# A fused cross-attention and mixture-of-experts kernel: order of the expert steps, writer of the ones columns, last steps and head of TensorE's queue changed

### What does this kernel compute?

```python
# x: (4, 512, 128), context: (4, 77, 128), 16 heads of 8, 8 experts, hidden 176
def xattn(x, ctx):
    q = (x @ w_q + b_q).reshape(B, S, 16, 8)
    k, v = split(ctx @ w_kv + b_kv)
    logits = einsum('bshd,bzhd->bhsz', q, k) - triu(ones(S, Z)) * 1e12
    out = einsum('bhsz,bzhd->bshd', softmax(logits), v).reshape(B, S, 128)
    return out @ w_out + b_out

def expert(x, w1, b1, w3, b3, w2, b2):
    return silu((x @ w1 + b1) * (x @ w3 + b3)) @ w2 + b2

def ffn(x):
    scores = softmax(x @ gate_w.T)
    _, idx = top_k(scores + gate_b, 2)          # two experts of eight for each token
    y = sum of scores[idx] * expert_idx(x)
    return y + shared_expert(x)                 # a ninth expert that all tokens pass

x = x + xattn(layernorm(x), ctx)
x = x + ffn(layernorm(x))
```

### What was edited?

Shared step 1 moves ahead of the first pair, so that two shared steps stand in front of eight pairs, and block 1 is transposed at the top of step 0. GpSimd scatters one pair instead of two ahead of the sends of batch 3. The ones columns of all four batches are written by one ScalarE instruction in place of two VectorE copies, the second of which stood in attention tile 3. TensorE gets nine products of a constant tile with itself ahead of its first product and two more between `turn_x(0)` and `queries(0)`. At the end `down(26)` comes ahead of `turn_h(27)` on TensorE, and `final(1)` ahead of the last `move_y` on VectorE.

```diff
--- before.py
+++ after.py
@@ -53,7 +53,7 @@
     return [(kind, s) for s in range(first, end)]
 
 
-SEQ = steps("shared", 0, 1) + steps("pair", 0, NLS) + steps("shared", 1, 2) + steps("pair", NLS, FIRST_LATE) \
+SEQ = steps("shared", 0, 2) + steps("pair", 0, FIRST_LATE) \
     + steps("shared", 2, 3) + steps("pair", FIRST_LATE, NSB) + steps("shared", 3, NSH)
 NSTEP = len(SEQ)
 
@@ -117,6 +117,7 @@
         stats1, mv1, veps1, rstd1 = sb("stats1", NI * 6), sb("mv1", NI * 2), sb("veps1", NI), sb("rstd1", NI)
         stats2, mv2, veps2, rstd2 = sb("stats2", NI * 6), sb("mv2", NI * 2), sb("veps2", NI), sb("rstd2", NI)
         nmr2, mhalf, act_first = sb("nmr2", NI), sb("mhalf", NT), sb("act_first", NT)
+        filler = sb("filler", P)
         xn1, xt = sb("xn1", S), sb("xt", S)
         q_hi, q_lo = ([sb(f"q_{n}{i}", S, f32r) for i in range(2)] for n in ("hi", "lo"))
         lg = [sb(f"lg{i}", HZP) for i in range(2)]
@@ -201,6 +202,7 @@
 
         x0_in, x_in, kv_in, attn_in, wo_in = sem("x0_in"), sem("x_in"), sem("kv_in"), sem("attn_in"), sem("wo_in")
         gw_in, w2_in, dead_in, fill_in = sem("gw_in"), sem("w2_in"), sem("dead_in"), sem("fill_in")
+        filler_ready = sem("filler_ready")
         pads, up_folded, gw_folded = sem("pads"), sem("up_folded"), sem("gw_folded")
         rank_consts = sem("rank_consts")
         k_proj, k_bias, k_split, kb_ready, kb_lo0 = (sem(n) for n in ("k_proj", "k_bias", "k_split", "kb_ready", "kb_lo0"))
@@ -483,10 +485,9 @@
             rstd2_step(3)
             send(2, range(1, NT))
             second_copy(3)
-            for s in range(2):
-                scatter(s)
+            scatter(0)
             send(3, range(NT))
-            for s in range(2, NSB):
+            for s in range(1, NSB):
                 scatter(s)
 
         @block.scalar
@@ -576,6 +577,10 @@
             move_xt(0)
             q_upper(0)
             place_values()
+            act.wait_ge(attn_in, 32)
+            act.wait_ge(vw_zero_rest, 1)
+            act.activation(vw[:, :].rearrange("p (b n v) -> p b n v", b=B, v=VC)[:, :, :, HD],
+                           cst[:, C_ZM:C_ZM + NZC * HEADS].unsqueeze(1).broadcast_to([P, B, NZC * HEADS]), ACT.Copy).then_inc(ones_ready, 1)
             for i in range(NI + 2):
                 b, t = divmod(i, NT)
                 if 1 <= i <= NI:
@@ -601,7 +606,7 @@
                     router_exp(b - 2)
             move_block(0)
             for j in range(NSTEP + 1):
-                if 0 < j < NSTEP - 1:
+                if j + 1 < NSTEP:
                     move_block(j + 1)
                 if j == 0:
                     move_aot(B - 1)
@@ -613,8 +618,6 @@
                     move_ht(j - 1)
                 if j < NSTEP:
                     tanh_step(j)
-                if j == 0:
-                    move_block(1)
                 if j == 2:
                     move_x2(B - 1)
                 if j == 1:
@@ -878,14 +881,7 @@
                 dve.wait_ge(fin_a, b + 1)
                 dve.tensor_tensor(mine, mine, zl[b][:, :, 1, :], ALU.add).then_inc(fin_ready, 1)
 
-            def unit_columns(batches):
-                n = len(batches)
-                if batches[0] > 0:
-                    dve.wait_ge(vw_zero_rest, 1)
-                dst = vw[:, :].rearrange("p (b n v) -> p b n v", b=B, v=VC)[:, batches[0]:batches[-1] + 1, :, HD]
-                dve.tensor_copy(dst, cst[:, C_ZM:C_ZM + NZC * HEADS].unsqueeze(1).broadcast_to([P, n, NZC * HEADS])) \
-                    .then_inc(ones_ready, 1)
-
+            dve.memset(filler[:, :], 1.0).then_inc(filler_ready, 1)
             dve.memset(vw[:, 0:NZC * VW_W], 0.0).then_inc(vw_zero, 1)
             dve.wait_ge(x0_in, 16)
             stats1_step(0)
@@ -900,8 +896,6 @@
             dve.tensor_tensor(kb_lo[0][:, :].rearrange("p (h z) -> p h z", h=GH),
                               k_lo[:, 0:Z].bitcast(f32).unsqueeze(1).broadcast_to([P, GH, Z]),
                               cst[:, C_HM:C_HM + GH].unsqueeze(2).broadcast_to([P, GH, Z]), ALU.mult).then_inc(kb_lo0, 1)
-            dve.wait_ge(vw_zero, 1)
-            unit_columns(range(1))
             q_lower(0)
             dve.wait_ge(x_in, 16)
             stats1_step(1)
@@ -939,8 +933,6 @@
                     carry_step(b - 2)
                 if t == 3 and b >= 2:
                     places(b - 2)
-                if i == 3:
-                    unit_columns(range(1, B))
                 if i in (1, 4):
                     stats1_step(2 if i == 1 else 3)
                     ln1(2 if i == 1 else 3)
@@ -974,6 +966,8 @@
                 if j == 1:
                     shift2(B - 1)
                     block_counts(1)
+                if j == NSTEP + 1:
+                    final(1)
                 if j >= 2 and j != 4:
                     move_y(j - 2)
                 if j == 2:
@@ -989,7 +983,7 @@
                     block_rows(2)
                 if j == NSTEP:
                     final(0)
-            for b in range(1, B):
+            for b in range(2, B):
                 final(b)
 
         @block.tensor
@@ -1068,7 +1062,6 @@
                     pe.wait_ge(ones_ready, 1)
                 if i == NT:
                     pe.wait_ge(vw_rest_in, 16 * len(PIECES))
-                    pe.wait_ge(ones_ready, 2)
                 if i >= 1:
                     pe.wait_ge(ao_ready, i)
                 o = (i % 2) * VW_W
@@ -1206,12 +1199,19 @@
                 wm = w2m_sb[HS:P, c1] if kind == "shared" else w2_up[s % RING][HS:P, :]
                 pe.matmul(y1, hm[HS:P, :], wm, start=False, stop=True).then_inc(y_ready, 1)
 
+            def idle_products(n):
+                for _ in range(n):
+                    pe.matmul(ps_t[:, BANK:BANK + P], filler[:, :], filler[:, :], start=True, stop=True)
+
+            pe.wait_ge(filler_ready, 1)
+            idle_products(9)
             pe.wait_ge(kv_in, 48)
             pe.matmul(ps_t[:, 0:B * Z], wkv_sb[:, 0:D], ctx_sb[:, :], start=True, stop=True).then_inc(k_proj, 1)
             for b in range(B):
                 last = pe.matmul(ps_m[0:Z, b * D:(b + 1) * D], ctx_sb[:, b * Z:(b + 1) * Z], wkv_sb[:, D:2 * D], start=True, stop=True)
             last.then_inc(vp_ready, 1)
             turn_x(0)
+            idle_products(2)
             queries(0)
             for i in range(NI + 2):
                 b, t = divmod(i, NT)
@@ -1255,17 +1255,17 @@
                     up(j)
                 if j == 0:
                     project(B - 1)
-                    pick(1)
-                    turn_block(1)
+                if j == NSTEP:
+                    down(j - 2)
                 if 1 <= j <= NSTEP:
                     turn_h(j - 1)
-                if j >= 2:
+                if j >= 2 and j != NSTEP:
                     down(j - 2)
                 if j == 2:
                     turn_x2(B - 1)
                 if j == 4:
                     rank_tokens(B - 1)
-                if 0 < j < NSTEP - 1:
+                if j + 1 < NSTEP:
                     pick(j + 1)
```

### What does the profiler show before the change?

How to read it: one execution, slowest core, us unless ns; L and a number is a source line. 1 busy time by engine, 2 the same in 40 slices (tenths; PEclk the granted TensorE clock), 3 DMA queues, 4 the chain that set the end, 5 groups by cost and what they waited for, 6 DMA issues and landing times.

```text
span 219.7 us, 4226 instructions
## 1 busy us (share of the span) xinstructions
PE 175.9 (80%) x1309; PEld 141.8 (65%) x1309; DVE 154.7 (70%) x396; ACT 108.9 (50%) x216; POOL 116.6 (53%) x138
## 2 busy tenths in 40 slices
PE   0752999899799969976984777888699999999940
PEld 0612798688689859875873455566477777777630
DVE  4699789978988997899688058867435555555575
ACT  2312764674766465637403273455466666666510
POOL 2599770501793137622675740577776566666100
PEclk9999999999999979999799589999999999999997
DMA  6500101039831001100112410435434343211384
GB/s 153 186 3 3 15 8 8 7 58 408 353 107 41 26 19 48 53 0 4 37 49 68 130 40 0 111 97 140 109 110 118 85 115 106 67 48 52 104 339 155
DMA packets 18857, 19.68 MB, mean 90 GB/s; under 512 B 8211, under 2 KB 15251, under 8 KB 18564
## 3 DMA queue, kind: packets, MB, share of 16 engines
q1 hardware_dynamic: 15857, 14.10, 22.0%
q0 software_dynamic: 2304, 4.79, 6.0%
q10 hardware_dynamic: 675, 0.54, 0.7%
HBM read 13.42 MB, written 6.91 MB: 93 GB/s over the span
## 4 chain that ended last, share of the span: by engine, by line
PE 42%; DVE 25%; issue 9%; POOL 8%; DMA 6%; ACT 6%; SPq 2%; POOLq 0%; DVEq 0%; ACTq 0%
PE ps_lg L1180 11%; DVE lg L671 6%; DVE mx L665 5%; PE ps_m L1079 5%; PE ps_t L1059 4%; POOL xs L416 4%; PE ps_t L1205 3%; PE ps_lg L1157 3%; PE ps_m L1190 3%; POOL xs L418 3%; DMA xs<-xpb,idx_b 2%; PE ps_x L1017 2%; PE ps_lg L1046 2%; DMA w_up<-w2m 2%; DVE lg L661 2%
## 5 line engine op out<-in xcount | busy, mean ns | idle before, releaser
L1079 PEld LDWEIGHTS ps_m<-vw,pt 128*128 128x128 f32 x320 | 37.8, 193 | 2.6 <-issue 1.9
L1180 PE MATMUL ps_lg<-w_up_sb,xbt 128*128 (+1 forms) x112 | 39.5, 477 | 0.0
L1079 PE MATMUL ps_m<-vw,pt 128*128 128x99 f32 (+1 forms) x320 | 38.7, 276 | 0.9 <-DVE x_all L680 0.8
L425 POOL DMA_INDIRECT zs<-vw,x_all x28 | 26.9, 959 | 18.4 <-DVE vw L870 12.6
L1059 PE MATMUL ps_t<-cst,lg 128*128 128x128 f32 x160 | 26.6, 304 | 8.0 <-ACT lg L517 4.8
L848 DVE TENSOR_TENSOR lg<-ps_lg,lg 128x352 f32<-128x352 f32 x28 | 14.6, 523 | 25.6 <-ACT lg L556 25.6
L517 ACT ACTIVATE lg<-lg 128x1232 f32<-128x1232 f32 x16 | 19.6, 1228 | 22.2 <-DVE lg L671 22.2
L525 ACT ACTIVATE pt<-ps_t 128x512 f32<-128x512 f32 (+1 forms) x48 | 23.6, 520 | 13.2 <-PE ps_t L1059 13.0
L1059 PEld LDWEIGHTS ps_t<-cst,lg 128*128 128x128 f32 x160 | 20.1, 157 | 11.8 <-ACT lg L517 6.7
L856 DVE SCALAR_TENSOR_TENSOR h_sb<-lg 128x352 f32<-128x352 f32 x28 | 14.7, 525 | 15.2 <-ACT lg L568 14.6
L556 ACT ACTIVATE lg<-ps_lg 128x352 f32<-128x352 f32 x28 | 13.0, 463 | 22.2 <-PE ps_lg L1180 22.2
(11 more groups left out here) (179 smaller groups left out, 354.7 us busy)
## 6 DMA issues: line engine op xcount, KB each, us to landing
vw<-zs SPq DMA_DIRECT2D x4, 512.0 KB, 5.6
x_all<-xs SPq DMA_DIRECT2D x28, 66.0 KB, 2.0
w_up_sb<-w_up SPq DMA_DIRECT2D x1, 1584.0 KB, 6.6
up_last_sb<-up_last SPq DMA_DIRECT2D x1, 1584.0 KB, 9.9
pt<-xs SPq DMA_DIRECT2D x12, 66.0 KB
x_all<-x SPq DMA_DIRECT2D x1, 768.0 KB, 6.3
w_up<-w2m SPq DMA_DIRECT2D x20, 32.0 KB, 2.3
w2a_sb<-w2a SPq DMA_DIRECT2D x1, 576.0 KB
```

The costliest lines, as they stand in the source:

```text
L425: pool.indirect_dma_start(zs, bass.IndirectOffsetOnAxis(ap=xblk[k][:, i * ROW + P:i * ROW + P + 1].bitcast(u32), axis=0), yo[k][:, i * D:( ...
L1079: last = pe.matmul(ps_m[:, o + w0:o + w1], tile_of(pt[i % 2], c), vw[:, v0 + w0:v0 + w1], start=(c == 0), stop=(c == NZC - 1))
L1180: last = pe.matmul(dst, tile_of(xbt[j % 2], i), w_up_sb[:, cols], start=True, stop=True)
```

### What were the times without the change?

| | before |
|---|---|
| median of three executions | 221.84 us (221.68 to 222.98) |
| the profiled execution: its own time, its span | 221.47 us, 219.7 us |
| busy: TensorE, VectorE, GpSimd, ScalarE | 175.9, 154.7, 116.6, 108.9 us |

### What was expected?

The span was taken as a chain through TensorE and VectorE; gains of 1.8, 0.9, 1.6 and 1.1 us sum to 5.4 us, 216.4 us, set at 216.8 us for absorption by other waits, range 214.4 to 219.4.

### What happened to the run time?

Faster: a run takes 1.0% less time than it did.

| | before | after |
|---|---|---|
| median of 18 executions of each | 222.0 us (219.43 to 223.86) | 221.44 us (217.12 to 224.5) |
| the profiled execution: its own time, its span | 221.47, 219.7 us | 217.12, 215.3 us |
| busy: TensorE, VectorE, GpSimd, ScalarE | 175.9, 154.7, 116.6, 108.9 us | 177.4, 151.4, 119.4, 110.2 us |

The measured ratio is 0.9895, 95% interval 0.9854 to 0.9935: 1.05% faster, about 2.3 us of 222.0. The ratio leaves out executions that are over 1.5% above the fastest of their kernel; the medians of all 18 differ by 0.56 us only. The execution with the trace was the fastest of the 18, so the trace shows what the change can bring, and not yet what it brings as a rule. The profiled execution of before was an ordinary one: the fastest of before took 219.43 us, 2.3 us more than the fastest of the changed kernel.

What follows compares the result with a forecast made beforehand.

Steps and rivals of the forecast that it cites:

- the head: Start of the kernel: fillers raise TensorE's speed for the query product and the products ahead of it, 1.8 us.
- the end: Last expert steps: step 26's down products no longer wait for step 27's gate, about 1.1 us of VectorE's 1.30 us idle.
- The ones copy of tile 3: Attention tile 3: VectorE's 0.96 us copy on the chain moves into ScalarE's idle time, 0.9 us.
- Both together: The fillers' 1.8 us at the start and the ones copy's 0.9 us, 2.7 us at the first expert step.
- The order of the steps: Start of the expert steps: with a shared step as step 1 only pair 0's load stands ahead, 1.6 us counted.

### Why was the forecast right in direction and wrong in size?

Forecast was 216.8 us, 5.0 us faster; measured was a ratio of 0.9895 (0.9854 to 0.9935), about 2.3 us (1.4 to 3.2). **The main cause of the shortfall is that two parts of the sum met a second wait close behind the one that the change took away: the head with the ones copy, forecast at 2.7 us, was worth 1.43 us behind attention tile 6, and the end, forecast at 1.1 us, was worth nothing. With 1.6 us from the new order of the steps that leaves about 3.0 us even in the fastest execution of the changed kernel (217.12 us).** That execution is 4.35 us ahead of the profiled one of before, but 1.25 us of it arose between tiles 7 and 15, where the execution of before had a stretch at 1.2 GHz and this one had none; the fastest executions of the two kernels, 217.12 and 219.43 us, are 2.3 us apart.

The medians of all executions differ by 0.56 us only, and where a trace shows what takes the rest, it is mostly TensorE's speed. Two ordinary executions of the changed kernel (221.46 and 221.22 us) ended 4.35 and 4.1 us behind its fastest one. In both a low-clock stretch at tile 8 made 20 value products take 3.2 to 3.3 us in place of 2.39 and cost 1.7 us, and one at tile 12 cost 1.6 us, as it does in the profiled execution of before; a low clock in the head that lasted to 26 us and beyond, in one of them after a late rise, cost 0.5 and 1.9 us by tile 7. With 31 more filler products in TensorE's pauses of the last attention tiles and in one wait for a load, the changed kernel's median was 219.22 us in place of 221.44 and its spread 2.5 us in place of 7.4; the same products in the kernel before changed nothing (222.48 us, ratio 1.0004). These were six executions against 18 earlier ones, and the intervals of their ratios to the kernel before overlap (0.9813 to 0.992, 0.9854 to 0.9935); so the traces show what the stretches cost, and the executions with more fillers support it without settling it.

Point by point:

- *The head, 1.8 us, from fillers that bring TensorE's speed up before the query product.* The speed rose as forecast and the first tile came 1.96 us earlier in the fastest execution. It needed the ones columns off VectorE too, which the forecast did not see: with the fillers alone the first tile gained 0.78 us, since VectorE was inside its 3.54 us ones copy, and the kernel took the time of before (ratio 0.9998). Nor can the times show what the fillers bring: the changed kernel without them took as long as with them (ratios 0.9902 and 0.9895 to the kernel before). Nor is the rise of speed certain: in one ordinary execution the key and value products still ran at half speed, and the first tile was 0.28 us earlier than before.
- *The ones copy of tile 3, 0.9 us.* Failed: the lead was 2.15 us at tile 3 and 2.22 us at tile 4, behind it. In the changed kernel without the fillers, where the head brought 0.17 us, tiles 3 and 4 led by 0.26 and 0.32 us. The copy was on the chain of waits, but with it gone VectorE waited for TensorE at the same place, 0.33 us for the value products and 0.27 us for the logits. A duration on a chain says what ended last, not by how much.
- *Both together, 2.7 us at the first expert step.* Failed: at tile 7 the lead was 1.43 us. Tile 4's value products wait for SyncE's copies of the values, 25 of them issued one by one over 21.3 us, and start 1.26 to 1.27 us behind the last issue in the traces of the kernel before, the changed kernel, and the changed kernel without fillers alike. Only the earlier start of the copies, 1.46 us, passed that point. The forecast had no term for these copies. In the two ordinary executions TensorE itself came later to this place (1.95 and 1.55 us behind the last issue), so there the copies were not what held it.
- *The order of the steps, 1.6 us.* Right: from tile 15 to step 1 the lead grew by 1.6 us in the fastest execution, and the two ordinary ones won 1.8 and 2.0 us there on the kernel before. With the new order put alone into the kernel before, it won 1.9 us there too; 1.3 us of that went again in two low-clock stretches of its trace, and its time, a ratio of 0.9962 (0.9923 to 1.0001), is not clear of the kernel before.
- *The end, 1.1 us.* Failed: VectorE still idled 1.30 us ahead of step 26's result. The forecast read the one wait that the change removes, for step 27's gate on TensorE. But the down products also wait until VectorE has emptied their PSUM bank, and VectorE does that behind the same gate: in both traces they start 1.00 us after the gate does.
- *The time as one number.* The forecast added rows of a single trace and took its clock for the kernel's. What a change saves in one execution stands beside a spread of 3 to 7 us between executions of the same kernel.

Behind this stands what the Trainium skill says ("TensorE: Matmul & The Clock Gate", Part 1): "the default state is throttled, and activity releases the throttle", and the point of release differs between runs of one kernel. The traces agree: the same first product took 0.79 us in one execution and 1.39 us in another, with the same nine fillers ahead of it.

Not settled: why the same pauses of 0.98 and 0.61 us at tile 8 end full speed in some executions and not in others; and whether the kernel before has such stretches at tile 8 in some executions, since none of its traces, nor those of its variants, shows one there, while three of the six traces of the changed kernel and its variants do. Not tested are the ones columns and the order of the last steps each by itself.

### What carries over to other kernels?

Before a duration on the chain is counted as a gain, look for the next arrival at the same place: another wait of the same instruction (a bank to be emptied, a long row of small copies in a queue) stood less than a microsecond behind in three places of this kernel. When TensorE works with pauses, take several traces, or at least the spread of the times, before a change of 1% is read off one of them; the fastest trace shows what is possible, an ordinary one where it is lost. Filler products are to be tried in the pauses behind which a trace shows slow products: here they took 2.2 us off the median of one version and nothing off the other, and those at the head were no gain by themselves.

### What did the runs show of the hardware?

- VectorE's ones copy took 3.54 us for 160 columns in the head, while GpSimd cleared another part of the same tile (3.69 us), and 1.04 us for 480 columns in tile 3; the slow copy ended 0.16 us behind GpSimd's instruction. On ScalarE all 640 columns took 1.36 us. This agrees with the Trainium skill ("SBUF — State Buffer", Who interferes with whom): a copy on VectorE can need the port pair that it shares with GpSimd, and then one waits for the other. By the same section ScalarE waits for none; no run here shows that, as ScalarE's instruction came when GpSimd's clearing was over.
- A late load and the clock added up. A load that ended 1.4 us later, in a wait of TensorE, cost 2.8 us: the clock fell in the wait, and the next up products took 2.55 us in place of 1.35.
- The load of pair 0 ended 19.7 to 20.3 us behind tile 15's subtraction in six traces (19.71 in the kernel before, 20.00 after), and 21.3 and 21.6 us behind it in two (fillers alone, and fillers in the wait for this load): an arrival about 1.5 us late that is not explained, as large as what one part of the change was to bring.
